# SiLU attention's scores in a decoder kernel: even and odd heads in separate halves of the rows, each with its own PSUM bank, and one transfer per half

## The chip, the cores and the metric

One Trainium2 chip, 8 NeuronCores. Each core computes one tile of 128 tokens of one of two sequences (4 tiles by 2 sequences); the cores do not talk to each other. The time is the device time of the slowest core in microseconds.

## The reference, cut to what matters

A decoder of six residual layers: a selective state space layer, an attention to a context with SiLU in the place of softmax, a mixture of experts, a causal linear attention, a softmax attention to the same context, and a second mixture of experts. The change touches the second layer only:

```python
q = _split_heads(query @ Wq.T + bq)      # 16 heads of 8
k = _split_heads(key @ Wk.T + bk)        # 154 keys
v = _split_heads(value @ Wv.T + bv)
scores = jnp.einsum('bhqd,bhkd->bhqk', q, k) * SCALE
scores = jnp.where(mask == 0, NEG_INF, scores)
attn = jax.nn.silu(scores)
out = jnp.einsum('bhqk,bhkd->bhqd', attn, v)
out = out.transpose(0, 2, 1, 3).reshape(B, Sq, HIDDEN)
return out @ Wo.T
```

## The kernel before

Each engine runs a program written out by hand (`@block.sync` for SyncE, `gpsimd`, `vector`, `scalar`, `tensor`), and semaphores order them (`wait_ge` on one engine, `then_inc` on another). There is no scheduler: an engine does its instructions in the order of the code, so an instruction that waits holds up all that stand behind it on its engine.

The 512 tokens that a core carries are worked in two halves of 256 (`NB`, `S`, index b). After the state space layer (pairs of states p = 0 to 15, up to about 88 us), the SiLU attention of half 0 runs, then that of half 1, with the first experts' products between the groups of half 1.

*Splitting.* A head has only 8 features (`HD`), and scores must be exact to more than bf16. So queries and keys are each split into three bf16 parts (high, middle, low), and 8 products of parts (`SLOTS`: high-high, high-middle, and so on) are added by stacking them along the contraction: 8 slots of 8 features. `kparts` and `qparts` hold the parts by the parity of the head: rows 0 to 63 carry even heads, 64 to 127 odd heads, 8 heads each. Transfers from SBUF to SBUF on SyncE's queue (line 387 onward) bring each part to its slot.

*Slots before.* Slot s takes rows 16s to 16s + 15 of `q_slots`: 8 rows of the even head and 8 of the odd head of a pair hp. One transfer of 16 partitions brings a slot of a half (line 396), 8 per half; each waits for its part to be ready (`xq_high`, `xq_middle`, `xq_low`). Both heads of a pair share the 128 rows, so the keys of one head must be zero in the other's rows: `kz[:, j]` for the first 128 keys, `kz_last` for the last 32 of both heads side by side. VectorE clears both at the program's start (lines 629 and 630); 32 transfers fill them (lines 391 and 392).

*Scores.* `scores(b, g)` (line 1632) handles a group of four heads, in three units. Units 0 and 1 hold two heads each (256 tokens per head, 128 keys, banks 0 and 1 of `SCORE_BANK`), unit 2 the last 32 keys of all four heads (bank 2). A unit's bank first gets the mask by a product with the identity (`masked`, `identb`), then the head products are added. ScalarE applies SiLU to each unit as it comes (line 1317) into `weights` and frees the bank: a unit of the next group waits for the activation that freed its bank (`xa_ready`). `values(b, g)` (line 1664) needs the group's three activations.

*The order around it.* TensorE's list starts at line 1736; for half 0 it is: scores of groups 0, 1 and 2; the transposition of the normalised second half (`norm(1, 1)`); values of group 0; the query product of half 1 (`silu_queries(1)`); scores of group 3; values of groups 1 to 3. ScalarE copies the transposed half (`xt_copy(1, 1)`) behind the first activation of group 2, and writes the high part of half 1's queries (`high_queries(1)`, line 1282) behind the first activation of group 3. VectorE then makes the middle and low parts (lines 714 to 719), and SyncE moves them. Behind half 0's activations ScalarE sums and shifts the softmax attention's query weights (lines 1219 and 1231) and scales products of TensorE (line 1305). Half 1's first group waits, among others, for all transfers of its queries (`xq_slots1`, line 1638).

Of the kernel before, what the change touches and what calls it, by code (L numbers as in the profile page):

```python
# [17 lines left out]
BF16 = mybir.dt.bfloat16  # L18
# [8 lines left out]
P = 128  # L27
# [136 lines left out]
def build(nc, x_d, valid_d, mask_d, maskr_d, pack_d, out_d):  # L164

    with ExitStack() as ctx:
# [55 lines left out]
        def room(buffer, at, *shape):  # L222
# [10 lines left out]
        qparts = sb("qparts", [P, NB, 3, S], BF16)  # L233
        kparts = sb("kparts", [P, 3, KPAD], BF16)
        q_slots = sb("q_slots", [P, NB, HP, S], BF16)
        kz = sb("kz", [P, 2, HP, P], BF16)
        kz_last = sb("kz_last", [P, HP, 2, 32], BF16)
        vp = sb("vp", [P, 2, H * 32])
        vrd0 = sb("vrd0", [P, G, P])
        att = sb("att", [P, 2, 5, S])  # L240
# [48 lines left out]
        pr = room(hst, 2048, G, P)  # L289

        names = """ld_x0 ld_x1 ld_first ld_inner ld_mixer ld_xatt ld_moe0 ld_linatt ld_soft ld_moe1 ld_mask ld_valid stored
            zeroed parts_zeroed kz_zeroed rest_ready part_middle sq_term consts mv_ready var_ready rstd_ready shift_ready xn_ready xt_psum xt_ready res
            skip_ready wconv_ready rows_psum taps_added aexp acol_ready conv_psum z_psum z_copied xc_ready xcm_ready zs_ready
            ssm_psum dt_psum part_hi parts_ready relu_ready exp_ready soft_ready small_ready log_ready lr_ready du_ready delta_ready
            b_psum c_psum da_ready c_ready dbu_ready h_ready hc_ready first_hc_ready end_hc_ready0 end_hc_ready1 y_added
# [74 lines left out]
        @block.sync  # L370
        def _(sp):

            xv = x_d.rearrange("(t p) d -> p t d", p=P)
            for b in range(NB):
                sp.dma_start(x_res[:, b * TT:(b + 1) * TT, :], xv[:, b * TT:(b + 1) * TT, :]).then_inc(s["ld_x%d" % b], 16)
            for pk in ("first", "inner", "mixer", "xatt", "soft", "moe0", "linatt", "moe1"):
                sp.dma_start(w[pk]["all"][:, :], pack_d[pk]).then_inc(s["ld_" + pk], 16)
                if pk == "inner":
                    sp.dma_start(valid[:, :], valid_d).then_inc(s["ld_valid"], 16)
                if pk == "soft":  # L380
                    sp.dma_start(mask_i[:, 0, :, :], mask_d).then_inc(s["ld_mask"], 16)
                    sp.dma_start(mask_i[:, 1, :, :], maskr_d).then_inc(s["ld_mask"], 16)


            sp.wait_ge(s["xk_low"], 1)
            sp.wait_ge(s["kz_zeroed"], 2)
            for slot, (_, k) in enumerate(SLOTS):
                for j in range(2):
                    at = SLOT * slot + HD * j
                    rows = slice(DK * j, DK * (j + 1))  # L390
                    sp.dma_start(kz[at:at + HD, j], kparts[rows, k, 0:P]).then_inc(s["xk_slots"], 16)
                    sp.dma_start(kz_last[at:at + HD, :, j, :], kparts[rows, k, P:KPAD]).then_inc(s["xk_slots"], 16)
            for b in range(NB):
                for slot, (q, _) in enumerate(SLOTS):
                    sp.wait_ge(s[("xq_high", "xq_middle", "xq_low")[q]], b + 1)
                    sp.dma_start(q_slots[SLOT * slot:SLOT * (slot + 1), b],
                                 qparts[:, b, q, :]).then_inc(s["xq_slots%d" % b], 16)

            sp.wait_ge(s["res"], at_res(5, 1))
            sp.dma_start(out_d, x_res[:, OWN, :]).then_inc(s["stored"], 16)  # L400
            sp.wait_ge(s["stored"], 16)
# [192 lines left out]
        def _(dve):  # L594
# [31 lines left out]
                scaled(layer, b)  # L626

            v.memset(parts[:, :, :], 0.0).then_inc(s["parts_zeroed"], 1)  # L628
            v.memset(kz_last[:, :, :, :], 0.0).then_inc(s["kz_zeroed"], 1)
            v.memset(kz[:, :, :, :], 0.0).then_inc(s["kz_zeroed"], 1)  # L630
            moments(0, 0)
            scaled(0, 0)
            moments(0, 1)
# [415 lines left out]
        def _(act):  # L1049
# [258 lines left out]
            for b in range(NB):  # L1308
                for g in range(G):
                    if b * G + g >= 3:  # L1310

                        act.wait_ge(s["xo_psum"], b * G + g - 2)
                    for i in range(3):
                        u = (b * G + g) * 3 + i
                        act.wait_ge(s["xs_psum"], u + 1)
                        n = 2 if i < 2 else 1
                        a.activation(weights[(b * G + g) % 3][:, 2 * i:2 * i + n, :].rearrange("p j t -> p (j t)"),  # L1317
                                     ps[:, SCORE_BANK[i], 0:n * S], ACT.Silu,
                                     scale=HD ** -0.5).then_inc(s["xa_ready"], 1)
                        if b == 0 and (g, i) == (2, 0):  # L1320
                            xt_copy(1, 1)
                        if b == 0 and (g, i) == (3, 0):
                            high_queries(1)
                        if b == 0 and (g, i) == (3, 2):
                            query_sums(1)
                            query_shift(0)
                            query_shift(1)
                            for n in range(KQ_PAIRS):
                                query_keys(n)
                                query_keys(n + KQ_PAIRS)  # L1330
                            xt_copy(2, 0)
                            shares(0)
# [89 lines left out]
        def _(pe):  # L1422
# [209 lines left out]
            def scores(b, g):  # L1632

                if g == 0:
                    pe.wait_ge(s["masked_ready"], b + 1)
                    pe.wait_ge(s["identb_ready"], 1)
                    pe.wait_ge(s["xk_slots"], 16 * 4 * len(SLOTS))
                    pe.wait_ge(s["xq_slots%d" % b], 16 * len(SLOTS))
                    if b == 0:

                        pe.wait_ge(s["dbu_ready"], NB * PAIRS)
                        pe.wait_ge(s["c_ready"], NB * PAIRS)
                        pe.wait_ge(s["h_ready"], 2 * NB * PAIRS)
                for i in range(3):
                    u = (b * G + g) * 3 + i
                    bank = SCORE_BANK[i]
                    if u >= 3:
                        pe.wait_ge(s["xa_ready"], u - 2)
                    n = 2 if i < 2 else 1
                    mm(ps[:, bank, 0:n * S].rearrange("p (j t) -> p j t", j=n), identb[:, :],  # L1650
                       masked[:, i // 2, b:b + 1, :].to_broadcast([P, n, S]), stop=False, skip_group_check=True)
                    if i < 2:
                        for k in range(2):
                            h = 4 * g + 2 * i + k
                            ins = mm(ps[:, bank, half_cols(k)], kz[:, h % 2, h // 2, :], q_slots[:, b, h // 2, :],
                                     start=False, skip_group_check=True)
                    else:
                        for k in range(2):
                            hp = 2 * g + k
                            ins = mm(ps[64 * k:64 * k + 64, bank, 0:S], kz_last[:, hp].rearrange("p j k -> p (j k)"),  # L1660
                                     q_slots[:, b, hp, :], start=False, skip_group_check=True)
                    ins.then_inc(s["xs_psum"], 1)

            def values(b, g):
                n = b * G + g
# [71 lines left out]
            project(1)  # L1737
            scores(0, 0)
            scores(0, 1)
            scores(0, 2)  # L1740
            norm(1, 1)
            values(0, 0)
            silu_queries(1)
            scores(0, 3)
            values(0, 1)
            values(0, 2)
            values(0, 3)
            silu_output(0)
# [363 lines left out]
```

## Time and profile before

| | us |
|---|---|
| median of 3 runs | 181.88 |
| the runs | 181.88 to 183.95 |
| the profiled execution | 182.38 |
| its span, on the slowest core | 180.6 |
| spans of the 8 cores | 176.6 to 180.6 |
| TensorE busy | 154.3 (85%) |
| VectorE busy | 121.8 (67%) |
| ScalarE busy | 107.7 (60%) |
| GpSimd busy | 69.9 (39%) |

The profile is one execution on one core. Times in the rows are microseconds from the span's start. In a timeline a row is "start, busy time, engine, line, operation, out<-in, count", with the idle time of the engine ahead of it and what ended it in square brackets; PE is TensorE, PEld its weight loads, DVE is VectorE, ACT is ScalarE, SPq the DMA queue of SyncE. A row may merge several like instructions that follow each other (x2, x3); its busy time runs from the first one's start to the last one's end. A matmul's busy time includes the passage of its last columns through the array, so the next one starts before it ends: the distance of starts is the rate. An f32 matmul shows as two passes. Lines are those of the kernel before; helpers record all matmuls under line 1424.

### The profile page before, as it was taken

Reading aid. Unit: us, or ns where it says so; the run is one execution under the profiler, and the core shown is the slowest. Engines: PE = TensorE matmul, PEld = TensorE weight load, DVE = VectorE, ACT = ScalarE, POOL = GpSimd, SP = SyncE. Lnnn points to the kernel's source line nnn. Section 1 sums busy time; section 2 is a strip of 40 time slices with the busy share of each in tenths; the row PEclk is TensorE's granted clock in tenths of the full one; section 3 lists DMA queues with packets and bytes.
Section 4 is the critical chain, followed back from the end, with each engine's and each line's share of the span. In section 5 each row is a group of like instructions: output and inputs, shape, how many; then the busy total and the mean of one; then the engine's idle time right before and its main releaser. Section 6 shows DMA issues by size and latency. Waiting matters only on the chain.

```text
span 180.6 us, 2868 instructions; the slowest of 8 cores (176.6 to 180.6 us)
## 1 busy us (share of the span) xinstructions
PE 154.3 (85%) x970; PEld 88.7 (49%) x970; DVE 121.8 (67%) x270; ACT 107.7 (60%) x281; POOL 69.9 (39%) x73
## 2 busy tenths in 40 slices
PE   7887576898779897999899779989878998799991
PEld 2465432334445663553453644455355784357930
DVE  5788999999999999998412544057970335277244
ACT  3169996957869569999479766327643341176100
POOL 1120257949987956787082100012530000135010
PEclk9999979999999999999999999999996569999999
DMA  5899970000000000021002200000000000000000
GB/s 82 244 320 315 319 281 4 2 0 8 15 17 15 16 8 0 0 74 44 0 4 53 65 0 4 0 0 0 0 0 4 2 4 4 0 0 0 0 0 20
DMA packets 6895, 8.67 MB, mean 48 GB/s; under 512 B 2912, under 2 KB 5728, under 8 KB 6752
## 3 DMA queue, kind: packets, MB, share of 16 engines
q1 hardware_dynamic: 6880, 8.48, 16.4%
q8 instruction: 8, 0.13, 0.3%
q14 instruction: 7, 0.06, 0.1%
HBM read 7.04 MB, written 0.07 MB: 39 GB/s over the span
## 4 chain that ended last, share of the span: by engine, by line
PE 38%; DVE 24%; ACT 16%; issue 11%; POOL 6%; DMA 3%; SPq 1%; POOLq 0%; DVEq 0%; ACTq 0%
PE ps L1424 35%; DVE hst L757 10%; ACT ps L1172 4%; DMA w_inner<-pack_inner 3%; POOL hc L506 3%; PE ps L1432 2%; DVE dbu L742 1%; ACT hst L1305 1%; DVE relu_u L890 1%; ACT w_soft L1231 1%; POOL att L360 1%; ACT hst L1368 1%; DVE xn L620 1%; ACT expu L1219 1%; ACT cbc L1185 1%
## 5 line engine op out<-in xcount | busy, mean ns | idle before, releaser
L506 POOL TENSOR_TENSOR hc<-hst,cbc 128x1024 f32<-128x1024 f32 x14 | 33.0, 2357 | 14.3 <-DVE hst L757 14.3
L1424 PE MATMUL ps<-hc,w_first 128*128 128x512 f32 x64 | 31.3, 611 | 3.6 <-POOL hc L506 3.5
L413 POOL TENSOR_TENSOR rstd<-veps,mhalf 128x2 f32<-128x2 f32 x10 | 7.0, 701 | 67.6 <-DVE veps L615 67.6
L1172 ACT ACTIVATE ps<-delta,acol 128x256 f32<-128x256 f32 x64 | 27.1, 473 | 5.4 <-DVE hst L757 5.2
L742 DVE TENSOR_TENSOR dbu<-du,ps 128x1024 f32<-128x1024 f32 x16 | 19.4, 1218 | 1.0
L757 DVE TENSOR_TENSOR_SCAN hst<-ps,hst,dbu 128x512 f32<-128x512 f32 x16 | 19.6, 1268 | 0.2
L757 DVE TENSOR_TENSOR_SCAN hst<-ps,dbu 128x512 f32<-128x512 f32 x16 | 19.0, 1211 | 0.0
L1424 PEld LDWEIGHTS ps<-hc,w_first 128*128 128x128 f32 x64 | 11.2, 194 | 14.9 <-issue 8.2
L1424 PE MATMUL ps<-parts 128*128 128x512 bf16 x66 | 17.4, 404 | 1.2 <-DVE parts L628 1.2
L1424 PE MATMUL ps<-parts,pickb 128*128 128x256 bf16 x64 | 11.7, 283 | 5.6 <-ACT cbc L1185 5.6
L1424 PE MATMUL ps<-w_moe,xnT 128*128 128x512 f32 (+1 forms) x28 | 11.4, 518 | 0.9 <-ACT xnT L1055 0.9
L1317 ACT ACTIVATE att<-ps 128x512 f32<-128x512 f32 (+1 forms) x18 | 8.2, 527 | 5.6 <-PE ps L1424 5.6
L1424 PEld LDWEIGHTS ps<-parts,pickb 128*128 128x128 bf16 x64 | 5.3, 100 | 12.0 <-ACT cbc L1185 8.4
L1424 PEld LDWEIGHTS ps<-parts 128*128 128x128 bf16 x66 | 6.7, 104 | 9.0 <-issue 3.3
L620 DVE TENSOR_SCALAR xn<-x_res,mv,rstd 128x128 f32<-128x128 f32 x16 | 5.5, 381 | 6.2 <-POOL rstd L413 6.2
L1185 ACT COPY cbc<-ps 128x512 f32<-128x512 f32 x16 | 9.3, 582 | 0.0
L1055 ACT COPY xnT<-ps 128x256 f32<-128x256 f32 x8 | 3.0, 380 | 10.5 <-PE ps L1432 10.5
L1424 PE MATMUL ps<-masked,identb 128*128 128x512 bf16 (+1 forms) x24 | 8.3, 345 | 0.0
L1404 ACT ACTIVATE att<-ps,nmx 128x154 f32<-128x154 f32 x16 | 5.9, 427 | 1.8 <-DVE nmx L1012 1.8
L1424 PE MATMUL ps<-xc_both,w_mixer 128*128 128x256 f32 x16 | 4.0, 390 | 3.0 <-ACT xc_both L1072 3.0
L1424 PEld LDWEIGHTS ps<-w_xatt,w_soft 128*128 128x128 f32 x32 | 4.9, 190 | 2.9 <-issue 2.9
L918 DVE COPY oT<-ps 128x256 f32<-128x256 f32 x2 | 0.8, 424 | 8.1 <-PE ps L1424 8.1
(235 smaller groups left out, 318.5 us busy)
## 6 DMA issues: line engine op xcount, KB each, us to landing
w_soft<-pack_soft SPq DMA_DIRECT2D x1, 2060.0 KB, 16.4
q_slots<-qparts SPq DMA_DIRECT2D x16, 64.0 KB, 2.6
w_linatt<-pack_linatt SPq DMA_DIRECT2D x1, 897.0 KB, 19.1
w_xatt<-pack_xatt SPq DMA_DIRECT2D x1, 849.0 KB, 9.1
w_moe<-pack_moe SPq DMA_DIRECT2D x1, 588.0 KB, 17.3
w_moe<-pack_moe SPq DMA_DIRECT2D x1, 580.0 KB, 19.7
w_mixer<-pack_mixer SPq DMA_DIRECT2D x1, 552.0 KB, 6.9
w_inner<-pack_inner SPq DMA_DIRECT2D x1, 512.0 KB, 5.5
```

The source lines that it names most:

```text
L413: nc.gpsimd.tensor_tensor(rstd[:, b, :], veps[:, b, :], mhalf[:, :], ALU.pow).then_inc(s["rstd_ready"], 1)
L506: nc.gpsimd.tensor_tensor(hc[:, p % 2], hst[:, 2 * i:2 * i + 2], cbc[:, p % 2].rearrange("p k (o t) -> p k o t", o=1) .to_broadcast([P, 2, ...
L620: ins = v.tensor_scalar(xn[:, b, t, :], x_res[:, b * TT + t, :], mv[:, b, t, 0:1], rstd[:, b, t:t + 1], ALU.subtract, ALU.mult)
L742: v.tensor_tensor(dbu[:, p % 2], du[:, b].rearrange("p (o a) t -> p o a t", o=1) .to_broadcast([P, 2, DH, S]), ps[:, B_BANK[p % 2], :].rea ...
L757: v.tensor_tensor_scan(hst[:, n].rearrange("p a t -> p (a t)"), ps[:, DA_BANK[k], :], dbu[:, p % 2, k].rearrange("p a t -> p (a t)"), firs ...
L1055: a.copy(xt(b), ps[:, NORM_BANK[layer, b], 0:S]).then_inc(s["xt_ready"], 1)
L1172: ins = a.activation(ps[:, DA_BANK[k], dh * S + dh:(dh + 1) * S], delta[:, b, dh, dh:S], ACT.Exp, scale=acol[:, dh, n:n + 1])
L1185: a.copy(cbc[:, p % 2].rearrange("p k t -> p (k t)"), ps[:, C_BANK, :]).then_inc(s["c_ready"], 1)
L1317: a.activation(weights[(b * G + g) % 3][:, 2 * i:2 * i + n, :].rearrange("p j t -> p (j t)"), ps[:, SCORE_BANK[i], 0:n * S], ACT.Silu, sca ...
L1404: ins = a.activation(prob[:, at, :], ps[:, bank, k * KEYS:(k + 1) * KEYS], ACT.Exp, bias=nmx[:, at:at + 1], accum_out=den1[:, at:at + 1])
L1424: return nc.tensor.matmul(out, lhsT, rhs, start=start, stop=stop, **kw)
L1432: ins = nc.tensor.transpose(ps[:, NORM_BANK[layer, b], tile_cols(i)], xn[:, b, t, :], ident)
```

## The change

`q_slots` and the new `k_slots` hold even heads in rows 0 to 63 and odd heads in rows 64 to 127, a slot being 8 rows in either half. No row of one parity meets the other's, so no zeros are needed: `kz`, `kz_last` and their memsets go. A transfer covers 8 partitions: 16 for the keys (all 160 at once), 16 per half for the queries, which were 8.

The products of a group contract over 64 rows each. Even heads go to bank 0, odd heads to bank 1, so the two products of a pair write to different banks; the last 32 keys go to four strips of 32 partitions of bank 2, strip by head. The masks of banks 0 and 1 now both come ahead of the four products. Bank 0 is reported full after the third of them, bank 1 after the fourth. ScalarE writes a unit's two heads, which are now 2 apart, with a stride (`to[:, i:4:2, :]`).

In TensorE's list for half 0, values of group 0 come ahead of scores of group 2, and values of group 1 ahead of scores of group 3. ScalarE copies the transposed second half behind the last activation of group 1.

```diff
-        kz = sb("kz", [P, 2, HP, P], BF16)
-        kz_last = sb("kz_last", [P, HP, 2, 32], BF16)
+        k_slots = sb("k_slots", [P, HP, KPAD], BF16)
...
-            sp.wait_ge(s["kz_zeroed"], 2)
             for slot, (_, k) in enumerate(SLOTS):
                 for j in range(2):
-                    at = SLOT * slot + HD * j
-                    rows = slice(DK * j, DK * (j + 1))
-                    sp.dma_start(kz[at:at + HD, j], kparts[rows, k, 0:P]).then_inc(s["xk_slots"], 16)
-                    sp.dma_start(kz_last[at:at + HD, :, j, :], kparts[rows, k, P:KPAD]).then_inc(s["xk_slots"], 16)
+                    at = DK * j + HD * slot
+                    sp.dma_start(k_slots[at:at + HD, :, :],
+                                 kparts[DK * j:DK * (j + 1), k, :]).then_inc(s["xk_slots"], 16)
             for b in range(NB):
                 for slot, (q, _) in enumerate(SLOTS):
                     sp.wait_ge(s[("xq_high", "xq_middle", "xq_low")[q]], b + 1)
-                    sp.dma_start(q_slots[SLOT * slot:SLOT * (slot + 1), b],
-                                 qparts[:, b, q, :]).then_inc(s["xq_slots%d" % b], 16)
+                    for j in range(2):
+                        at = DK * j + HD * slot
+                        sp.dma_start(q_slots[at:at + HD, b],
+                                     qparts[DK * j:DK * (j + 1), b, q, :]).then_inc(s["xq_slots%d" % b], 16)
...
-            v.memset(kz_last[:, :, :, :], 0.0).then_inc(s["kz_zeroed"], 1)
-            v.memset(kz[:, :, :, :], 0.0).then_inc(s["kz_zeroed"], 1)
...
-                        a.activation(weights[(b * G + g) % 3][:, 2 * i:2 * i + n, :].rearrange("p j t -> p (j t)"),
-                                     ps[:, SCORE_BANK[i], 0:n * S], ACT.Silu,
+                        to = weights[(b * G + g) % 3]
+                        a.activation(to[:, i:4:2, :] if i < 2 else to[:, 4:5, :],
+                                     ps[:, SCORE_BANK[i], 0:n * S].rearrange("p (j t) -> p j t", t=S), ACT.Silu,
                                      scale=HD ** -0.5).then_inc(s["xa_ready"], 1)
-                        if b == 0 and (g, i) == (2, 0):
+                        if b == 0 and (g, i) == (1, 2):
                             xt_copy(1, 1)
...
-                for i in range(3):
+                def masks(i):
...
+                masks(0)
+                masks(1)
+                for k in range(2):
+                    for j in range(2):
+                        rows = slice(DK * j, DK * (j + 1))
+                        hp = 2 * g + k
+                        ins = mm(ps[:, SCORE_BANK[j], half_cols(k)], k_slots[rows, hp, 0:P], q_slots[rows, b, hp, :],
+                                 start=False, skip_group_check=True)
+                        if k:
+                            ins.then_inc(s["xs_psum"], 1)
+                masks(2)
+                for k in range(2):
+                    for j in range(2):
+                        rows, strip = slice(DK * j, DK * (j + 1)), 32 * (2 * k + j)
+                        ins = mm(ps[strip:strip + 32, SCORE_BANK[2], 0:S], k_slots[rows, 2 * g + k, P:KPAD],
+                                 q_slots[rows, b, 2 * g + k, :], start=False, skip_group_check=True)
+                ins.then_inc(s["xs_psum"], 1)
...
             scores(0, 0)
             scores(0, 1)
-            scores(0, 2)
             norm(1, 1)
             values(0, 0)
+            scores(0, 2)
             silu_queries(1)
+            values(0, 1)
             scores(0, 3)
-            values(0, 1)
```

Two places in the engines' orders, first before, then with the change. TensorE around the transposition in half 0 (`masked`: mask products, `kz` and `kz_last`: head products, `w_first,xn`: the transposition, `att` or `hst`: values, `xnT,w_xatt`: the query product of half 1), before:

```order
L1424 MATMUL ps<-masked,identb 128x256
L1424 MATMUL ps<-q_slots,kz_last 64x256 x2
L1432 MATMUL ps<-w_first,xn 128x128 x2
L1424 MATMUL ps<-att,vp 32x256 x4
L1424 MATMUL ps<-att,vrd 128x256
L1424 MATMUL ps<-xnT,w_xatt 128x256
L1424 MATMUL ps<-masked,identb 128x512
L1424 MATMUL ps<-q_slots,kz 128x256 x2
```

The first two rows are the end of group 2, the last two the start of group 3, which follows the query product at once. With the change:

```order
L1422 MATMUL ps<-masked,identb 128x256
L1422 MATMUL ps<-q_slots,k_slots 32x256 x4
L1430 MATMUL ps<-w_first,xn 128x128 x2
L1422 MATMUL ps<-att,vp 32x256 x4
L1422 MATMUL ps<-att,vrd 128x256
L1422 MATMUL ps<-masked,identb 128x512 x2
L1422 MATMUL ps<-q_slots,k_slots 128x256 x4
L1422 MATMUL ps<-masked,identb 128x256
L1422 MATMUL ps<-q_slots,k_slots 32x256 x4
L1422 MATMUL ps<-xnT,w_xatt 128x256
L1422 MATMUL ps<-att,vp 32x256 x4
L1422 MATMUL ps<-att,vrd 128x256
```

The first two rows are now the end of group 1. Group 2 stands between values of group 0 and the query product, and values of group 1 ahead of group 3, whose masks follow the last row.

ScalarE from the last activation of group 1 in half 0 to the high part of half 1's queries (`qparts`), before:

```order
L1317 ACTIVATE att<-ps 128x256
L1317 ACTIVATE hst<-ps 128x512
L1055 COPY xnT<-ps 128x256
L1317 ACTIVATE hst<-ps 128x512
L1317 ACTIVATE hst<-ps 128x256
L1317 ACTIVATE att<-ps 128x512
L1282 ACTIVATE qparts<-ps,w_xatt 128x256
```

and with the change:

```order
L1315 ACTIVATE att<-ps 128x256
L1052 COPY xnT<-ps 128x256
L1315 ACTIVATE hst<-ps 128x2x256 x2
L1315 ACTIVATE hst<-ps 128x256
L1315 ACTIVATE att<-ps 128x2x256
L1279 ACTIVATE qparts<-ps,w_xatt 128x256
```

The copy moved ahead of group 2; the high part still follows the first activation of group 3.

## Rows read from the trace of the kernel before

**Rows 1.** The page's head: the span.
```profile
span 180.6 us, 2868 instructions; the slowest of 8 cores (176.6 to 180.6 us)
```
**Rows 2.** The chain that ended last, 80 to 125 us: start, us, what.
```profile
95.10 0.60 ACT att L1317
95.70 0.36 ACT qparts L1282
...
98.62 2.46 ACT w_soft L1231 x8
...
105.25 12.35 PE ps L1424 x84
```
**Rows 3.** TensorE's timeline, half 0: group 0, then values and the query product.
```profile
88.53 0.38 PE L1424 MATMUL ps<-masked,identb 128*128 128x512 bf16 x1
88.75 0.38 PE L1424 MATMUL ps<-q_slots,kz 128*128 128x256 bf16 x2
...
89.40 0.27 PE L1424 MATMUL ps<-masked,identb 128*128 128x256 bf16 x1
...
89.84 0.39 PE L1424 MATMUL ps<-masked,identb 128*128 128x512 bf16 x1
...
92.87 0.64 PE L1424 MATMUL ps<-att,vp 128*32 128x256 f32 x8
...
93.97 0.60 PE L1424 MATMUL ps<-xnT,w_xatt 128*128 128x256 f32 x2
94.41 0.38 PE L1424 MATMUL ps<-masked,identb 128*128 128x512 bf16 x1
```
**Rows 4.** ScalarE in the timeline: activations of half 1's first two groups.
```profile
106.66 1.34 ACT L1317 ACTIVATE att<-ps 128x512 f32<-128x512 f32 x3
...
107.14 0.86 ACT L1317 ACTIVATE att<-ps 128x512 f32<-128x512 f32 x2
...
108.65 1.36 ACT L1317 ACTIVATE hst<-ps 128x512 f32<-128x512 f32 x3 [0.65 <-PE ps L1424]
```
**Rows 5.** VectorE in the timeline of the start, behind the memsets.
```profile
2.90 0.49 DVE L605 BATCH_NORM_STATS2 stat<-x_res 128x6 f32<-128x128 f32 x2 [0.44 <-DMA x_res<-x]
```
**Rows 6.** The timeline of SyncE's DMA queue: issues of keys, then of queries.
```profile
42.12 0.79 SPq L391 DMA_DIRECT2D kz<-kparts  x1
...
62.43 0.61 SPq L392 DMA_DIRECT2D kz_last<-kparts  x1
75.78 25.24 SPq L396 DMA_DIRECT2D q_slots<-qparts  x16
...
96.09 0.55 SPq L396 DMA_DIRECT2D q_slots<-qparts  x1
...
100.44 0.59 SPq L396 DMA_DIRECT2D q_slots<-qparts  x1
```
**Rows 7.** DMA issues: out<-in, count, KB each, median us to landing.
```profile
q_slots<-qparts SPq DMA_DIRECT2D x16, 64.0 KB, 2.6
...
kz_last<-kparts SPq DMA_DIRECT2D x16, 4.0 KB
```
**Rows 8.** The tile q_slots: its transfers.
```profile
DMA to landing us min/median/max: 2.4/2.6/2.7
```
**Rows 9.** TensorE's weight loads in the timeline: group 0 of half 0; start of half 1.
```profile
89.60 0.11 PEld L1424 LDWEIGHTS ps<-q_slots,kz_last 128*64 128x64 bf16 x2 [0.21 <-issue]
...
105.58 0.18 PEld L1424 LDWEIGHTS ps<-masked,identb 128*128 128x128 bf16 x1
```
**Rows 10.** TensorE's timeline: products in alternating halves of the rows (64*128).
```profile
101.21 2.37 PE L1424 MATMUL ps<-k,w_soft 64*128 64x154 f32 x32 [0.61 <-ACT w_soft L1231]
```
**Rows 11.** TensorE's timeline: products on 64 rows by 32 columns of the array (64*32).
```profile
125.18 0.53 PE L1424 MATMUL ps<-w_soft,w_inner 64*32 64x128 f32 x20
```
**Rows 12.** Stretches of 1 us: busy time of PE, PEld, DVE, ACT, POOL; granted clock, DMA.
```profile
22.00:23.00 1.00, 0.00 (x0) 0.00 (x0) 1.00 (x2) 1.00 (x4) 0.00 (x0) 1.00 1.05 350
...
25.00:26.00 1.00, 1.00 (x5) 0.29 (x4) 1.00 (x2) 1.00 (x4) 1.00 (x1) 0.50 0.73 294
```

More of the change, by code:

```diff
@@ L291, in build @@
         names = """ld_x0 ld_x1 ld_first ld_inner ld_mixer ld_xatt ld_moe0 ld_linatt ld_soft ld_moe1 ld_mask ld_valid stored
-            zeroed parts_zeroed kz_zeroed rest_ready part_middle sq_term consts mv_ready var_ready rstd_ready shift_ready xn_ready xt_psum xt_ready res
+            zeroed parts_zeroed rest_ready part_middle sq_term consts mv_ready var_ready rstd_ready shift_ready xn_ready xt_psum xt_ready res
             skip_ready wconv_ready rows_psum taps_added aexp acol_ready conv_psum z_psum z_copied xc_ready xcm_ready zs_ready
@@ L1636, in scores @@
                     pe.wait_ge(s["identb_ready"], 1)
-                    pe.wait_ge(s["xk_slots"], 16 * 4 * len(SLOTS))
-                    pe.wait_ge(s["xq_slots%d" % b], 16 * len(SLOTS))
+                    pe.wait_ge(s["xk_slots"], 16 * 2 * len(SLOTS))
+                    pe.wait_ge(s["xq_slots%d" % b], 16 * 2 * len(SLOTS))
                     if b == 0:
@@ L1643, in scores @@
                         pe.wait_ge(s["h_ready"], 2 * NB * PAIRS)
-                for i in range(3):
+                def masks(i):
                     u = (b * G + g) * 3 + i
-                    bank = SCORE_BANK[i]
                     if u >= 3:
@@ L1649, in scores @@
                     n = 2 if i < 2 else 1
-                    mm(ps[:, bank, 0:n * S].rearrange("p (j t) -> p j t", j=n), identb[:, :],
+                    mm(ps[:, SCORE_BANK[i], 0:n * S].rearrange("p (j t) -> p j t", j=n), identb[:, :],
                        masked[:, i // 2, b:b + 1, :].to_broadcast([P, n, S]), stop=False, skip_group_check=True)
[L1652 to L1662, printed above, removed]
+                masks(0)
[15 more added lines that the diff above has]
+                ins.then_inc(s["xs_psum"], 1)
             def values(b, g):
```

## Prediction

> **What bounds the kernel now.** I read the page's head first, then the chain that ended last for the stage that the change touches, then the timelines of TensorE, ScalarE and SyncE's DMA queue there, last the granted clock. The profiled execution took 182.38 us, its span 180.6 us [rows 1]: 1.8 us lie around the span, and it is 0.5 us over the median of 181.88. The change's sum is made in the span's times and added to the median; the 0.5 us is scatter.
>
> The SiLU attention runs from 88.5 to about 119 us. The reader is to see that its chain has no slack [rows 2]: TensorE up to the activation at 95.10, then ScalarE (the high part of the second half's queries ends at 95.70 + 0.36 = 96.06; sums and shifts of the query weights follow), then TensorE without a break for 12.35 us from 105.25, until VectorE takes the output at 117.6. So whatever delays the high part of the queries, or the first score of the second half (its first weight load is at 105.58 [rows 9]), moves the end one for one, and TensorE time saved between 105.6 and 117.6 comes off the end.
>
> The score groups are dense. A mask product of 512 columns starts 0.22 us before what follows it (88.53 to 88.75), two kz products take 0.22, the mask of 256 columns with the two kz_last products 0.44: a group takes 1.31 us, 88.53 to 89.84 [rows 3]. It keeps step with ScalarE, whose activations of 512 columns start 0.48 us apart (106.66 to 107.14); one alone lasts 0.60 [rows 2, 4].
>
> **The memsets and the keys: nothing.** VectorE's first work after the memsets starts at 2.90, after 0.44 us without anything to do until x landed [rows 5]. So both memsets are over before x is there; had x landed sooner, the change would gain what of them lay behind it, 2.5 us at the most. The keys' 32 issues ran from 42.12 to 63 [rows 6], and the keys are read at 88.5; 16 issues end some 10 us sooner, for nobody. The activations write the same elements in another order: I cost that at nothing, since ScalarE stood idle 0.65 us before the next group of the second half [rows 4].
>
> **The transfers of the queries.** The trace has transfers of the new form, 8 partitions from 64 rows: those of the keys. From 42.12 to 62.43 there are 31 steps of 0.655 us [rows 6], and every other one is a kz_last of 4 KB, a quarter of a kz [rows 7]: size does not set it. The old query transfers, 16 partitions and 64 KB, stepped by (100.44 - 96.09) / 7 = 0.62 us. So an issue takes 0.62 to 0.66 us on SP whatever it moves; I take 0.65, the nearer form, and 2.6 us to landing (2.4 to 2.7) [rows 8].
>
> First half: 16 issues from 75.78, the last at 75.78 + 15 x 0.65 = 85.5, landed at 88.1. The first score starts at 88.53: hidden with 0.4 us to spare. If that cover goes, each tenth beyond it delays the stage by a tenth.
>
> Second half: the last of 8 transfers landed at 100.44 + 2.6 = 103.0, and TensorE came at 105.6: 2.6 us of slack. Now the last lands 15 x 0.65 + 2.6 = 12.35 us after the high part, and TensorE arrives 9.5 us after it (105.58 less 96.06). Both count from the high part, so the difference holds wherever that falls: a new wait of **2.85 us** at the first score of the second half (2.2 with 0.62 and 2.4; 3.1 with 0.66 and 2.7). Behind it on TensorE's queue stand all four groups, the expert products between them, all values and the output, so the whole chain waits.
>
> **When the high part comes.** It follows the first activation of group 3. That moves, because a group's first activation now needs both banks masked and four products issued, and because values of group 1 stand ahead of group 3.
> - Group 0: two masks 0.43; 0.10 for a weight load that isn't hidden when the shape of the weights changes (the loader stood idle 0.21 us before kz_last at 89.60 [rows 9], and the mask ahead, half of 512 columns, streams for 0.11); one pair of products 0.11; the last pair 0.27 to its end; 0.04 to ScalarE: 0.95. First activation at 89.5 instead of 89.2.
> - Group 1 waits for the second activation of group 0: it starts 0.48 later, lasts 0.60, then 0.14 to TensorE (ScalarE's end at 98.62 + 2.46 = 101.08 to the product at 101.21 [rows 2, 10]), one mask 0.22, and 0.10 + 0.11 + 0.27 + 0.04. That is 1.96 us from one group's first activation to the next one's, where three activations took 1.34. First activation at 91.4.
> - TensorE ends group 1 at 91.7, transposes to 92.0, values of group 0 in 1.10 (92.87 to 93.97) to 93.1, group 2 in 1.08 (below) to 94.2, the query product in 0.44 (93.97 to 94.41) to 94.6, values of group 1 to 95.7 [rows 3], then 0.95: first activation of group 3 at 96.7, where it was 95.10.
>
> So the high part ends **1.6 us** later. Bounds: 1.0 if the banks come free sooner and no change of shape shows, 2.3 if pairs run one after the other.
>
> **What TensorE saves.** Products in different rows overlap in this trace: 32 passes over 64-row weights, 154 columns each, take 2.37 us, 0.074 a pass [rows 10]; a 128-row pass of 256 columns takes 0.22 (the query product has two), so 154 would take 0.13. 20 passes over 64 x 32 strips, 128 columns each, take 0.53 us [rows 11], 0.027 a pass, where 128-row passes of that width would take 0.11. So four key products should take 0.22 instead of 0.43, and four strips 0.12, where two kz_last products with their hidden part took 0.23. A group: 0.43 + 0.22 + 0.11 + 0.12 = 0.88; with two of its four changes of shape showing, 1.08 against 1.31. That saves 0.23 a group, 0.9 us over the second half's four. Bounds: 1.7 saved with no change showing; 1.2 lost with no overlap and four changes (0.43 + 0.43 + 0.11 + 0.23 + 0.40 = 1.60).
>
> Which of the changes show is open: kz_last after a mask lost 0.10 [rows 9], the strips of [rows 11] stand right after a full-width product, without idle time ahead of them. The Trainium skill, TensorEngine Tiling (Array Packing), section Key Properties, says that a change of tiling mode, not of the tile alone, drains TensorE. By that all four would show here: 0.2 us more a group, and about 0.3 more before the high part, +1.1 us, 186.5 us. The rows bear it out for one change and not for the other.
>
> **Sum:** 1.6 + 2.85 - 0.9 = +3.55 us; 181.88 + 3.55 = **185.4 us**, from 183.4 to 188.5 by the ends of the terms (1.0 + 2.2 - 1.7 and 2.3 + 3.1 + 1.2).
>
> **Rivals.**
> - *TensorE's clock falls in the new wait.* TensorE did nothing from 22 to 23 us, and from 25 to 26 the granted clock was 0.50, 1.2 instead of 2.4 GHz [rows 12]. From 103.5 on TensorE has little work, and the new wait prolongs that, but the slices of the page show none behind the thin work of 99 to 105 before, so I hold it less likely than not. Half clock over the first 2.4 us of the second half costs 1.2: +4.75, 186.6 us. [...]
> - *The pairs don't overlap.* The high part 2.2 late, 0.4 lost by the groups (1.40 against 1.31): 2.2 + 2.85 + 0.4 = +5.45, 187.3 us. Against it stand [rows 10, 11]; they are f32, and no row shows bf16 pairs.
> - *The other side: the queries land in time.* If an issue of half the bytes took half the time, 16 would take what 8 took, no wait would arise, and 1.6 - 0.9 = +0.7 remains: 182.6 us, not slower. It decides below a step of 0.46 us ((9.5 - 2.6) / 15). Against it: 4 KB and 64 KB step alike [rows 6, 7].
>
> **How the numbers follow.** Forecast 0.50, clock 0.22, no overlap 0.13, in time 0.12, and 0.03 for a gain that I don't see. 2% (3.64 us, about what a measurement of this kernel can tell from no change) ends at 185.5, just above the forecast, so 0.42 of the forecast counts as slower, with 0.9 of the clock and of no overlap: 0.53 in all. Faster by over 2%: 0.03. Within 2%: 0.44. The range, 183.0 to 188.8, holds the forecast's ends, the clock and no overlap, and leaves out the queries in time.
>
> **What would show it.** Right: 16 issues per half in steps of 0.62 to 0.66; TensorE idle 2 to 3 us before the second half's first mask, released by q_slots' DMA; the high part's end near 97.7; groups of some 1.1 us after it. Wrong: steps near 0.3 or no idle time there; groups of 1.3 us or more; half clock after 108; a first score later than 88.7, which would show the first half's transfers late.

## The result, and the profile after

The changed kernel took 187.69 us (median of 4 runs, 186.32 to 187.72), the kernel before 181.88 us beside it: a ratio of 1.0275, 95% interval 1.0187 to 1.0364. It is slower; whether by more than 2% is left open by the lower end. The profiled execution was one of 187.69 us. Some executions of any kernel take some per cent longer, with the cores of one die or both at a lower clock; they are left out of the means and ratios of the experiments, and of the profiled executions below only e4's is one.

The page's head of the changed kernel, the span and the granted clock in 40 slices:
```profile
span 185.9 us, 2897 instructions; the slowest of 8 cores (183.0 to 185.9 us)
...
PEclk9999699999999999999999965999998589999999
```
The span grew from 180.6 us [rows 1]. A slice is 4.65 us; the slices to look at are the "65", 107 to 116 us, in the second half of the SiLU attention.

The chain that ended last, after (start, us, what):
```profile
97.40 0.60 ACT att L1315
98.00 0.38 ACT qparts L1279
98.39 0.60 SPq L395
...
107.53 0.60 SPq L395
108.13 0.04 issue
108.18 2.32 DMA q_slots<-qparts
110.49 0.24 issue
110.73 14.02 PE ps L1422 x88
```
Behind the high part the chain has left ScalarE, whose query weights stood there [rows 2], for SyncE's queue: 16 issues, the first at 98.39, the last at 108.18, (108.18 - 98.39) / 15 = 0.653 us a step, as the keys' steps were [rows 6]. The last one landed 2.32 us after it was issued, and TensorE begins.

TensorE's timeline, after (start, us, line, operation, shape, count; in brackets the idle time before, and what ended it):
```profile
88.72 0.59 PE L1422 MATMUL ps<-masked,identb 128*128 128x512 bf16 x2
...
93.37 0.59 PE L1422 MATMUL ps<-masked,identb 128*128 128x512 bf16 x2
...
94.65 0.70 PE L1422 MATMUL ps<-xnT,w_xatt 128*128 128x256 f32 x2
95.28 0.64 PE L1422 MATMUL ps<-att,vp 128*32 128x256 f32 x8
...
96.39 0.59 PE L1422 MATMUL ps<-masked,identb 128*128 128x512 bf16 x2
...
100.97 0.71 PE L1422 MATMUL ps<-w_xatt,oT 128*128 128x128 f32 x4 [0.52 <-DVE oT L915]
103.51 2.37 PE L1422 MATMUL ps<-k,w_soft 64*128 64x154 f32 x32 [1.83 <-ACT w_soft L1228]
...
110.73 1.01 PE L1422 MATMUL ps<-masked,identb 128*128 128x512 bf16 x2 [2.60 <-DMA q_slots<-qparts]
...
117.40 0.59 PE L1422 MATMUL ps<-masked,identb 128*128 128x512 bf16 x2
117.93 0.39 PE L1422 MATMUL ps<-q_slots,k_slots 64*128 64x256 bf16 x4
118.25 0.28 PE L1422 MATMUL ps<-masked,identb 128*128 128x256 bf16 x1
118.47 0.29 PE L1422 MATMUL ps<-q_slots,k_slots 64*32 64x256 bf16 x4
118.69 0.64 PE L1422 MATMUL ps<-att,vp 128*32 128x256 f32 x8
```
Three things are to be seen. The first score waits for nothing, so the first half's transfers were hidden. Ahead of the second half's first mask TensorE stands 2.60 us until a transfer of queries lands; ahead of the query weights' products it stands 1.83 us, where it stood 0.61 [rows 10]. And a group at full clock takes 118.69 - 117.40 = 1.29 us, where it took 1.31 [rows 3]: the products got shorter and the group did not. Its steps are 0.53 for two masks, 0.32 for four products, 0.22 for the third mask and 0.22 for four strips. Each is 0.10 to 0.11 us more than its columns (0.43, 0.22, 0.11, 0.12 by the rates of [rows 3, 10, 11]).

ScalarE's activations in the first half, after:
```profile
89.68 1.36 ACT L1315 ACTIVATE att<-ps 128x512 f32<-128x512 f32 x3 [3.02 <-PE ps L1422]
91.57 1.36 ACT L1315 ACTIVATE att<-ps 128x512 f32<-128x512 f32 x3 [0.53 <-PE ps L1422]
...
97.40 0.60 ACT L1315 ACTIVATE att<-ps 128x512 f32<-128x512 f32 x1 [1.72 <-PE ps L1422]
```
From group to group 1.89 us, and the activation that the high part waits for comes 8.68 us after the first mask (97.40 less 88.72), where it came after 6.57 (95.10 less 88.53, [rows 2, 3]).

Stretches of 1 us after (busy time of PE, PEld, DVE, ACT, POOL; granted clock; DMA share, GB/s):
```profile
107.00:108.00 1.00, 0.45 (x4) 0.48 (x4) 0.00 (x0) 0.41 (x2) 0.00 (x0) 1.00 0.18 46
...
109.00:110.00 1.00, 0.00 (x0) 0.00 (x0) 0.90 (x8) 0.05 (x1) 0.00 (x0) 0.50 0.15 38
...
114.00:115.00 1.00, 1.00 (x3) 0.19 (x2) 0.00 (x0) 0.00 (x0) 0.00 (x0) 0.50 0.00 0
...
116.00:117.00 1.00, 1.00 (x9) 0.52 (x8) 0.19 (x1) 0.83 (x2) 0.00 (x0) 1.00 0.00 0
```
On this core TensorE's clock falls to 0.50 (1.2 of 2.4 GHz) inside the new wait and comes back only in the slice from 115 to 116. So the half's first group, the expert product behind it and the second group's masks run at half clock. (A granted clock of 1.00 is called full clock below.)

The same points on every core give a table that all experiments below use. Times are us after the core's own first mask product, worked out from each core's timelines; medians over the 8 cores of the profiled execution.

| kernel | high part ends | query-weight products | second half's first mask | output product | span, slowest core |
|---|---|---|---|---|---|
| before | 7.53 | 12.67 | 17.15 | 29.56 | 180.6 |
| after | 9.64 | 14.79 | 22.07 | 35.97 | 185.9 |
| e1, only the transfers | 7.53 | 12.67 | 20.37 | 35.18 | 186.7 |
| e2, after with 8 transfers | 9.64 | 14.78 | 20.52 | 32.87 | 183.9 |
| e3, after kept warm | 9.64 | 14.78 | 22.07 | 34.42 | 186.3 |
| e4, after in the old order | 8.94 | 14.08 | 21.35 | 35.89 | 189.4 |
| e5, after without pairs | 10.11 | 15.24 | 22.52 | 39.27 | 188.3 |
| e6, after, masks first | 9.71 | 14.85 | 22.12 | 36.00 | 188.1 |
| e7, e2 in the old order | 8.94 | 14.08 | 18.56 | 30.91 | 179.6 |
| e8, before with pairs in half 1 | 7.53 | 12.67 | 17.15 | 29.08 | 179.8 |

From the output product to the end it takes 58.3 to 58.6 us on a core whose clock holds, and up to 63.7 (e4) where it falls again later; on the slowest core of before it takes 62.5. That is the scatter of the times. The stages repeat to 0.05 us wherever the clock holds and no transfer is waited for; a first mask that waits for transfers comes within 0.25 us on the eight cores.

### The profile page after: what moved, and what is told of

Same layout as the page of the kernel before. It is cut to its first block, busy times and chain, and to the rows that moved or that the text cites. A ratio compares the mean times of both kernels' runs of the same rounds, so it can differ in the third digit from the quotient of the medians.

```text
span 185.9 us, 2897 instructions; the slowest of 8 cores (183.0 to 185.9 us)
## 1 busy us (share of the span) xinstructions
PE 156.3 (84%) x986; PEld 86.9 (47%) x986; DVE 120.7 (65%) x268; ACT 107.5 (58%) x281; POOL 70.0 (38%) x73
## 4 chain that ended last, share of the span: by engine, by line
PE 42%; DVE 22%; ACT 12%; issue 12%; SPq 5%; POOL 4%; DMA 1%; POOLq 0%; DVEq 0%; ACTq 0%
PE ps L1422 39%; DVE hst L754 9%; SPq L395 5%; ACT ps L1169 4%; PE ps L1430 2%; DVE relu_u L887 1%; POOL hc L505 1%; DMA q_slots<-qparts 1%; POOL att L359 1%; DVE dbu L739 1%; ACT cbc L1182 1%; DVE xn L619 1%; ACT att L1315 1%; DVE delta L692 1%; DVE stat L604 1%
## 5 line engine op out<-in xcount | busy, mean ns | idle before, releaser
L1422 PE MATMUL ps<-hc,w_first 128*128 128x512 f32 x64 | 30.8, 604 | 3.8 <-POOL hc L505 3.8
L1422 PE MATMUL ps<-parts 128*128 128x512 bf16 x66 | 18.6, 425 | 1.2 <-DVE parts L627 1.2
L1422 PE MATMUL ps<-w_moe,xnT 128*128 128x512 f32 (+1 forms) x28 | 12.3, 553 | 0.9 <-ACT xnT L1052 0.9
L1422 PE MATMUL ps<-xc_both,w_mixer 128*128 128x256 f32 x16 | 5.0, 471 | 3.0 <-ACT xc_both L1069 3.0
L887 DVE SCALAR_TENSOR_TENSOR relu_u<-ps,gate,relu_u 128x128 f32<-128x128 f32 x18 | 5.2, 342 | 1.5 <-PE ps L1422 1.5
```

The source lines that it names most:

```text
L887: ins = v.scalar_tensor_tensor(out, y, gate[:, b, t, e:e + 1], before, ALU.mult, ALU.add)
L1422: return nc.tensor.matmul(out, lhsT, rhs, start=start, stop=stop, **kw)
```

## The experiments

They ran beside the kernel before, in two groups with their own means of it: 181.38 us (180.61 to 181.93) for e1 to e4, 181.17 us (180.85 to 181.57) for e5 to e8. Times are compared only within a group. Where one run is given, its time shows no more than the direction.

**e1: the 16 transfers alone, in the kernel before.**
```diff
-                    sp.dma_start(q_slots[SLOT * slot:SLOT * (slot + 1), b],
-                                 qparts[:, b, q, :])
+                    for j in range(2):
+                        at = SLOT * slot + HD * j
+                        sp.dma_start(q_slots[at:at + HD, b],
+                                     qparts[DK * j:DK * (j + 1), b, q, :])
```


> The kernel before with one part of the change alone: each query transfer of 16 partitions split into two of 8 (16 per half), zeros, products and orders as before. Theory A (the transfers' issues make the wait): SP steps 0.65 us, TensorE idle about 2.9 us ahead of the second half's first mask, released by q_slots' DMA, high part still at 96.1; 2.9 us slower if the clock holds (184.8), 4 to 5 us slower if it falls in that wait. Rival B (the order of the groups and their banks costs the 5 us, the transfers little): within 1 us of before, 182 to 183.

Measured: 187.62 us (186.75 to 188.72) against 181.38, ratio 1.0344 (1.0258 to 1.043). The high part ends where it did, and TensorE's timeline of e1 (core 0) shows the first half's first mask, that half's output product, and the wait:
```profile
89.57 0.38 PE L1426 MATMUL ps<-masked,identb 128*128 128x512 bf16 x1
...
100.93 0.71 PE L1426 MATMUL ps<-w_xatt,oT 128*128 128x128 f32 x4 [0.52 <-DVE oT L920]
102.24 2.37 PE L1426 MATMUL ps<-k,w_soft 64*128 64x154 f32 x32 [0.60 <-ACT w_soft L1233]
...
109.89 0.58 PE L1426 MATMUL ps<-masked,identb 128*128 128x512 bf16 x1 [3.02 <-DMA q_slots<-qparts]
110.27 0.63 PE L1426 MATMUL ps<-q_slots,kz 128*128 128x256 bf16 x2
```
A kz pair that took 0.38 takes 0.63 behind it: half clock. Issuing the queries in twice as many pieces is enough for a slowdown as large as the whole change's, with nothing altered on TensorE: 3.22 us of wait in the table (20.37 less 17.15), and 2.4 us lost by the clock from there to the output (14.81 us instead of 12.41). The wait is longer than the 2.85 us foreseen by one step of the queue: ahead of the 13th issue it takes 1.03 us instead of 0.65, on all eight cores, for a reason that the traces don't show.

**e2: the changed kernel with one transfer a slot again.** Row p*8 + slot in place of slot*8 + p keeps 16 partitions in one transfer; sums over the rows don't depend on their order.
```diff
-                        sp.dma_start(q_slots[at:at + HD, b],
-                                     qparts[DK * j:DK * (j + 1), b, q, :])
+                    sp.dma_start(q_slots[slot:P:len(SLOTS), b], qparts[:, b, q, :])
```
(and the keys likewise)

> The changed kernel with slots laid in every eighth row, so that one transfer of 16 partitions brings a slot to both halves of the rows: 8 transfers per half again, products and orders as changed. Theory A: the wait of 2.6 us ahead of the second half's first mask goes, the high part stays at 98.3; 185.0 if the clock still falls in the gap ahead of the query weights' products (1.8 us idle), 183.0 if it falls no more. Rival B: little changes, 187 us. Rival C (what sets the time of a transfer's issue is the spread of its partitions): SP steps above 0.65 us and the wait stays.

Measured: 185.76 us against 181.38 (one run; all four executions lie between 185.66 and 186.17), and the wait for the queries is gone on every core. On three cores the first mask came at 19.26, on four at about 20.5, on one at 21.6. The rows of core 0 of e2 say why (stretches of 1 us, as above), beside its own idle time of 1.83 us ahead of them:
```profile
104.00:105.00 1.00, 0.72 (x10) 0.75 (x12) 0.24 (x1) 0.14 (x1) 0.72 (x1) 1.00 0.35 87
105.00:106.00 1.00, 1.00 (x13) 1.00 (x11) 0.36 (x2) 0.46 (x2) 0.00 (x0) 0.52 0.17 44
...
107.00:108.00 1.00, 1.00 (x9) 0.69 (x7) 0.00 (x0) 0.92 (x2) 0.00 (x0) 0.50 0.00 0
```
With the second wait removed, the first one, for ScalarE's query weights, still is followed by a fall of the clock on five of eight cores, in the middle of the products behind it.

**e3: the changed kernel with TensorE kept at work in both waits**, by products into a bank that nobody reads then.
```diff
+            keep_warm(8, LIN_OUT_BANK)
             pe.wait_ge(s["xa_ready"], 3 * G)
...
+            keep_warm(12, LIN_OUT_BANK)
             pe.wait_ge(s["kq_ready"], 5)
```


> The changed kernel with idle TensorE time filled: 8 products of zeros ahead of the query weights' products and 12 ahead of the second half's first mask, in a bank that nobody reads then. Theory (the fall of the clock costs about 2.1 us of the 12 that the second half's groups and values take): the wait for q_slots stays, TensorE at full clock from 108 to 125, groups of 1.29 us; 2 us faster than the changed kernel, 185.5 to 186. Rival (the fall costs nothing on the slowest core, since later half clock goes instead): same time as the changed kernel, 187 to 188.

Measured: no idle time of note in either wait, clock 1.00 there on all eight cores, and the output product at 34.42 instead of 35.97: 1.55 us is what the falls had cost. The time did not follow: 189.17 us (188.22 to 190.54) against 181.38, ratio 1.043 (1.0305 to 1.0555), no less than the changed kernel's 1.0275. Stretches of the slowest core of e3:
```profile
85.00:126.00 41.00, 37.38 (x262) 16.73 (x263) 13.23 (x53) 21.74 (x63) 6.45 (x7) 1.00 0.07 18
126.00:160.00 34.00, 30.60 (x350) 19.90 (x352) 18.23 (x67) 15.13 (x38) 5.93 (x10) 0.85 0.01 2
```
The slowest core of the changed kernel stood at 0.92 and 0.90 in these stretches. The clock kept up through the attention was lost behind it on that core, 62.15 us from the output to the end. Other cores of e3 kept 1.00 to the end, and the median span of its eight cores is 183.0 us, where the changed kernel's is 184.1; the time is that of the slowest core. Whether one fall brings on or spares another isn't settled by this.

**e4: the changed kernel with the groups in the order of before** (scores of groups 2 and 3 ahead of what they were moved behind, the copy of xT with them).
```diff
+            scores(0, 2)
...
-            scores(0, 2)
...
-            values(0, 1)
...
+            values(0, 1)
```


> The changed kernel with TensorE's and ScalarE's order of before in the first half (scores of groups 0, 1, 2 in a row, values of group 1 behind group 3, the copy behind group 2's first activation). Theory A: groups of the first half stand 1.9 us apart on ScalarE (two banks masked before four products), the high part ends near 97.7 instead of 98.4, all behind it 0.7 us sooner: 187.0. Rival (the new order is what delays the high part by 2.1 us): high part near 96.2, 185 to 185.5.

Measured: the high part at 8.94, 0.70 us sooner, the first mask at 21.35, 0.72 sooner, the output product at 35.89, only 0.08 sooner: the clock took the rest. 187.58 us (187.53 and 187.63) against 181.38, ratio 1.0342 (1.025 to 1.0435). So the new order is 0.70 of the high part's 2.11 us. ScalarE's timeline has the other 1.41; first the kernel before (first mask at 88.53), then e4 (core 1, first mask at 89.19):
```profile
89.17 2.68 ACT L1317 ACTIVATE att<-ps 128x512 f32<-128x512 f32 x6 [2.69 <-PE ps L1424]
...
90.15 1.36 ACT L1315 ACTIVATE att<-ps 128x512 f32<-128x512 f32 x3 [3.02 <-PE ps L1422]
92.03 1.36 ACT L1315 ACTIVATE att<-ps 128x512 f32<-128x512 f32 x3 [0.53 <-PE ps L1422]
93.92 0.60 ACT L1315 ACTIVATE hst<-ps 128x512 f32<-128x512 f32 x1 [0.53 <-PE ps L1422]
```
The first activation is 0.96 after the mask, where it was 0.64: 0.32 more. Then 1.89 from group to group, ScalarE idle 0.53 each time, since a group now begins only when both banks are free: where three activations in a row took 1.34 us [rows 4], that is 0.55 more, twice: 1.42 in all.

**e5: the changed kernel with one half's products after the other's**, each with its mask ahead, in place of alternating halves.
```diff
-                masks(0)
-                masks(1)
-                for k in range(2):
-                    for j in range(2):
+                for j in range(2):
+                    masks(j)
+                    for k in range(2):
```


> The changed kernel with the pairs taken apart: mask of bank 0, both even heads, mask of bank 1, both odd heads, then the last keys as changed. Theory (products of a pair in different halves of the rows run at once, and each change of weight shape costs 0.1 us): two products of one half run one after the other, two more changes of shape a group, so groups of about 1.7 us instead of 1.29 in the second half, and the stretch from its first mask to the output product 13.9 us instead of 12.35 at full clock. Rival (pairs gain nothing): groups stay within 0.1 us of 1.29 but for the two changes, 1.5 us. For the first half: a first activation waits for one bank instead of two, so if the two banks are what delays the high part, it comes nearer to 8.9 us after the first mask than to 9.64.

Measured: 190.18 us against 181.17 (one run). TensorE's timeline of e5, core 1, at full clock:
```profile
118.62 0.38 PE L1422 MATMUL ps<-masked,identb 128*128 128x512 bf16 x1
118.93 0.39 PE L1422 MATMUL ps<-q_slots,k_slots 64*128 64x256 bf16 x2
119.25 0.39 PE L1422 MATMUL ps<-masked,identb 128*128 128x512 bf16 x1
...
120.32 0.64 PE L1422 MATMUL ps<-att,vp 128*32 128x256 f32 x8
```
Two products in the same half take 0.32 (118.93 to 119.25), as long as four alternating ones. Each stretch holds one change of shape, so pairs in different rows do overlap, fully. A group takes 120.32 - 118.62 = 1.70 us with six changes of shape. The high part was to come sooner, at 8.9, and came later, at 10.11: ScalarE's groups came nearer, 1.73 apart, but TensorE's longer groups took more than that back.

**e6: the changed kernel with all three masks of a group first**, so three changes of shape instead of four.
```diff
+                masks(2)
                 for k in range(2):
                     for j in range(2):
...
-                masks(2)
```


> The changed kernel with all three masks of a group ahead of its products: one change of weight shape less in a group. Theory (each change costs 0.1 us): groups of 1.19 us instead of 1.29 in the second half, first mask to output product 11.95 us at full clock; in the first half the third mask waits for the group's last activation, so the high part comes about 0.2 us later, 9.85 after the first mask. Rival (changes of shape cost nothing, the groups are limited otherwise): 1.29 and 12.35 as before.

Measured: 189.94 us against 181.17 (one run). TensorE's timeline of e6, core 5, at full clock:
```profile
117.20 0.70 PE L1422 MATMUL ps<-masked,identb 128*128 128x512 bf16 x3
117.83 0.61 PE L1422 MATMUL ps<-q_slots,k_slots 64*128 64x256 bf16 x8
118.38 0.64 PE L1422 MATMUL ps<-att,vp 128*32 128x256 f32 x8
```
1.18 us a group, 0.11 less, for one change of shape fewer. The high part moved by 0.07. The shortest stretch from first mask to output among the eight cores is 13.46 us, where it was 13.84: the 0.4 us of four groups. The first mask still waits for the transfers, and one run can't show 0.4 us in the time.

**e7: the edits of e2 and e4 together**, the changed kernel without the new wait and without the new order.

> The changed kernel with 8 strided transfers per half and the order of before: both repairs together. Theory: high part 8.94 us after the first mask, second half's first mask 9.6 later at 18.6 with no wait for q_slots, output product at 30.9 at full clock, 1.3 us behind the kernel before; in time 1 to 2 us above before where the clock holds, as its gap ahead of the query weights' products is 0.94 instead of 1.83 us. Rival (the gain of one eats the other): output product no sooner than 31.6.

Measured: the output product at 30.91, clock 1.00 up to it on seven of eight cores; 182.46 us (181.52 and 183.39) against 181.17, a ratio of 1.007. Over another choice of its four executions (181.52 to 185.85) the ratio is 1.0197 (1.0086 to 1.0308), so by its time alone e7 may be as fast as the kernel before or 3% slower; the stage tells more. The two edits together take back 5.06 of the 6.41 us (35.97 less 30.91). Without the wait and in the old order the two-bank groups still cost 1.35 us to the output (30.91 less 29.56).

**e8: the kernel before, with pairs and strided rows only where nothing waits for the first activation**, in the second half; three masks ahead, transfers as many as before.
```diff
+            def paired(g):
...
+                for k in range(2):
+                    for j in range(2):
+                        rows, hp = slice(DK * j, DK * (j + 1)), 2 * g + k
+                        ins = mm(ps[:, SCORE_BANK[j], half_cols(k)], kz[rows, j, hp, :], q_slots[rows, b, hp, :],
+                                 start=False, skip_group_check=True)
```


> The kernel before in its first half (zeros, one product over 128 rows, its order), rows of the two parities apart by strided transfers, and paired products with the masks first in the second half only. Theory: high part 7.53 and second half's first mask 17.15 as before, the four groups of the second half 0.1 us shorter each: output product at 29.15 instead of 29.56 after the first mask. That is 0.2% and less than the scatter of the times, so same time as before within 1%. Rival (pairing in the second half costs on ScalarE): output product at 29.6 or later.

Measured: everything up to the first mask as before, then 0.48 us saved to the output product (29.08 against 29.56), on all eight cores. TensorE's timeline of e8, core 1:
```profile
110.59 0.70 PE L1426 MATMUL ps<-masked,identb 128*128 128x512 bf16 x3
111.22 0.39 PE L1426 MATMUL ps<-q_slots,kz 64*128 64x256 bf16 x4
111.55 0.29 PE L1426 MATMUL ps<-q_slots,kz_last 64*32 64x256 bf16 x4
111.77 0.64 PE L1426 MATMUL ps<-att,vp 128*32 128x256 f32 x8
```
1.18 a group against 1.30 in the second half of before: four times 0.12. The time, 181.29 us (180.71 and 181.87) against 181.17 (180.85 to 181.57), can't be told from the kernel before: half a microsecond is less than what the later clock moves.

## Why the prediction came out as it did

The sign was as forecast, and so were the two delays that it rests on; the saving that was set against them did not come, and the clock fell. The time, 2.3 us above the forecast, lies inside the range partly by luck: the stage lost almost twice the sum, and behind it the slowest core of before happened to lose 1.7 us more to its clock than that of after. At the output product the change cost 35.97 - 29.56 = 6.41 us instead of 3.55: 2.11 for the high part, 2.81 for the wait ((22.07 - 9.64) less (17.15 - 7.53)), 0.06 saved by TensorE (12.35 us from first mask to output at full clock, from e3, instead of 12.41), and 1.55 for the clock.

- *The transfers: right.* 16 issues a half, steps of 0.653 us, landing 2.3 us after the issue. The wait of 2.85 measured 2.81, and e1 shows it by itself, 3.22 (0.38 of it the one slow step) in a kernel whose high part hadn't moved. The first half's transfers were hidden, as said.
- *The rival of queries in time is out*, by the same steps. e2 makes its condition true in another way, with half as many issues, and the wait goes.
- *The keys and the memsets: nothing,* as costed; the first score starts at 88.72, for nothing of theirs.
- *The overlap of pairs: right, for bf16 too* (e5). That rival is out as well.
- *TensorE's saving of 0.9: mis-sized, it is 0.06.* The failed step is "two of its four changes of shape showing". All four show, at 0.10 to 0.11 each, in the steps of the group above, and e6 takes one away and gains 0.11. The Trainium skill, TensorEngine Tiling (Array Packing), section Key Properties, has it that a change of tiling mode drains TensorE; the trace agrees, and the sentence on it in the prediction was the better guide than the reading of [rows 11], where one change seemed to cost nothing. It cost there too, inside a merged row (of before: the two kz_last of group 0, and the last full-width product ahead of the strips):
```profile
89.61 0.30 PE L1424 MATMUL ps<-q_slots,kz_last 128*64 128x256 bf16 x2
...
124.66 0.59 PE L1424 MATMUL ps<-w_moe,xnT 128*128 128x512 f32 x1
```
  From 124.66 to the first strip at 125.18 [rows 11] are 0.52 us, where the products ahead stand 0.43 apart. (That row's 0.53 us runs to the end of its last pass; the 20 passes start within 0.27 us, so 0.027 a pass was too high.) And the two kz_last, 0.297 us each, take 0.30 together: they ran side by side, so the 0.23 us to the next mask at 89.84 [rows 3] are 0.11 of columns and a second change, not columns alone. The group of before had paid two changes; the new one pays four, and the two more take back the 0.2 us that the pairs save.
- *The high part, 1.6: mis-sized, it is 2.11,* by the same step. The first activation (0.96 against 0.95) and the period (1.89 against 1.96) were good. But group 2 took 94.65 - 93.37 = 1.28 instead of 1.08, and the query product, now between strips and values, 95.28 - 94.65 = 0.63 instead of 0.44. These are 0.39 of the 0.51; transposes and the last group's start have the rest, 0.06 each.
- *The clock: a rival held at 0.22, and it happened* on all eight cores, for 1.55 us instead of 1.2 (no row showed the 2.4 us of half clock behind that 1.2); half clock after 108 us was among the prediction's own signs of being wrong. What made it look unlikely was read from the thin work of 99 to 105 us before. The prediction saw the second wait come but not that the first one, ahead of the query weights' products, grows as well: TensorE comes to it 0.89 us later (the first half's output product starts 100.97 - 88.72 = 12.25 us after the first mask, in e1, whose first half is that of before, 100.93 - 89.57 = 11.36), the query weights 2.12 later. On five cores of the changed kernel the clock fell behind that first wait already. There the slower products took some 1.2 us out of the second one (1.4 to 1.6 instead of 2.60 us idle), and the clock fell once more, within 1 us behind it. The Trainium skill, TensorE: Matmul & The Clock Gate, section HAM oscillation, describes such falls behind DMA waits; the trace agrees at the second wait (2.60 us for q_slots, then 0.50). e2 shows one behind a wait for ScalarE, and so does the fall of [rows 12]: the 1.50 us without work up to 23.06 ended on ScalarE.

What TensorE did before the falls, over the kernels: before, idle 0.60 us ahead of the query weights and nothing ahead of the first mask, no fall; e7, 0.94 and nothing, one core of eight; e2, 1.83 and nothing, five; e1, 0.60 and 3.0, all; after, 1.83 and 2.60 (1.4 to 1.6 where it had fallen already), all; e3, both filled, none.

From the output to the end the profiled executions differ the other way: the slowest core of before lost 4 us there to its clock (62.50 against 58.5), that of after 2.3 (60.64 against 58.3). The spans follow: 0.19 for the later first mask, 6.97 to the output on that core, less 1.86, is the 5.3 us between 180.6 and 185.9. Why the clock falls there on some cores and not on others isn't settled.

## What to carry to other kernels

Count DMA issues on the queue that feeds a critical product, not bytes: splitting each transfer in two took the stretch from the first issue to the last from 4.35 us [rows 6] to 9.79. Pairing products in the two row halves pays only with the changes of weight shape between them counted, so products of one shape belong together, and only where nobody waits for the first bank: e8 gains 0.48 us in the stage by it, too little to show in the time. A wait of two or three microseconds on TensorE is to be priced with the half clock behind it: here 1.83 us was followed by it on five cores of eight, 2.60 and more on all.

## What the runs showed of the hardware that was not expected

- A change of the weights' shape (128 x 128, 64 x 128, 64 x 32) cost TensorE 0.10 to 0.11 us at full clock each time, also between two bf16 products without any idle time around them.
- A transfer to every eighth partition, 16 of them, is issued as fast as one to 16 neighbouring ones and lands no later. The tile's transfers in e2 (core 4):
```profile
L390 SPq DMA_DIRECT2D q_slots<-qparts x16: 532/597/601, 76.5 to 103.4; - x16
...
DMA to landing us min/median/max: 2.0/2.0/2.0
```
  The issue takes 0.60 us (min, median, max in ns), the landing 2.0, where 16 neighbouring partitions took 2.6 [rows 8].
- Products for nobody in both waits (e3) kept the clock at 1.00 and gave 1.55 us back in the stage. The slowest core lost 3.9 us to its clock later (62.15 us from the output to the end against 58.3); whether the one brings on the other isn't shown.
